# Another order for the opening of a fused two-layer kernel: loads, masks, weight copies and transpositions reordered, kernel rates on GpSimd, decays and factors behind the routed product

## The edit

On the sync queue the sequence lengths, the low-rank and router weights and the base weights are issued ahead of the second four groups of `x`; `b_t` gets a semaphore of its own. The rates (the exponentials of the convolution kernel) keep their range reduction on VectorE, and their polynomial goes to GpSimd, between the gathers of session weights 5 and 6; the gathers of 6 and 7 follow the phases. ScalarE copies the condition of groups 0 and 1 before the router weights, and copies the base weights in two halves; it does all four GELUs of step 2 after the second one, and a one-element GELU follows the sine activations. The tanh of g = 0 comes after the condition copies. VectorE makes four masks ahead of the first masked condition, and does the decays after `turned_lo(0)`. TensorE transposes step 1 before the first product of step 2, and runs the kernel factors behind `linear_base(0, 3)`. Two semaphore declarations are left out of the diff.

```diff
@@ -390,14 +391,14 @@
                          ).then_inc(s_idx, 16)
             for i in range(2, GPT):
                 sp.dma_start(x_sb[:, i, :], xg[i]).then_inc(s_x[i], 16)
+            sp.dma_start(seq_sb[:, :], seq_len.rearrange("(one b) -> one b", one=1).broadcast_to([P, B])).then_inc(s_seq, 16)
+            sp.dma_start(ar_t, low_router_t.rearrange("(k p) n -> p k n", p=P)).then_inc(s_ar, 16)
+            sp.dma_start(wb_t, w_base_t.rearrange("(k p) o -> p k o", p=P)).then_inc(s_wb, 16)
             sp.dma_start(kai[:, :], bass.AP(tensor=a_im.tensor, offset=0, ap=[[0, 2], [NST, C], [1, NST]])).then_inc(s_kai, 16)
-            sp.dma_start(seq_sb[:, :], seq_len.rearrange("(one b) -> one b", one=1).broadcast_to([P, B])).then_inc(s_seq, 16)
-            sp.dma_start(kc[0:C, :, :], c_ri).then_inc(s_kci, 16)
-            sp.dma_start(ar_t, low_router_t.rearrange("(k p) n -> p k n", p=P)).then_inc(s_ar, 16)
             for i in range(GPT, 2 * GPT):
                 sp.dma_start(x_sb[:, i, :], xg[i]).then_inc(s_x[i], 16)
-            sp.dma_start(wb_t, w_base_t.rearrange("(k p) o -> p k o", p=P)).then_inc(s_wb, 16)
-            sp.dma_start(b_t, lora_b_t).then_inc(s_wb, 16)
+            sp.dma_start(b_t, lora_b_t).then_inc(s_bt, 16)
+            sp.dma_start(kc[0:C, :, :], c_ri).then_inc(s_kci, 16)
             sp.dma_start(bb_col[:, :], b_base_c).then_inc(s_bb, 16)
             sp.dma_start(clen_sb[:, :], conv_len.rearrange("(one b) -> one b", one=1).broadcast_to([P, B])).then_inc(s_clen, 16)
             sp.dma_start(perm_sb[:, :], perm_c).then_inc(s_l1, 16)
@@ -452,7 +453,7 @@
                     tok = slice(CPQ * B // 2 * i, CPQ * B // 2 * (i + 1))
                     sp.dma_start(y_rows[q][:, tok].rearrange("(k p) n -> p k n", p=P), y_tile(q)[:, :, tok]).then_inc(s_ys[q], 16)
 
-            sp.wait_ge(s_wbl, 1)
+            sp.wait_ge(s_wbl, 2)
             load_toeplitz(0)
             load_toeplitz(1)
             sp.wait_ge(s_hd, 2 * NG)
@@ -497,9 +498,22 @@
 
             G = nc.gpsimd
 
+            def kernel_rates():
+
+                pool.wait_ge(s_kx, 1)
+                frac, left = ks[:, 2, 0:NST + 1], ks[:, 1, 0:NST + 1]
+                for c in EXP_COEFFS[1:]:
+                    then(G.tensor_scalar(frac, frac, c, None, ALU.add))
+                    then(G.tensor_tensor(frac, frac, left, ALU.mult))
+                then(G.tensor_scalar(frac, frac, 1.0, None, ALU.add))
+                then(G.tensor_tensor(ke[:, :], frac, ksc[:, :].bitcast(F32), ALU.mult))
+                dt = ke[:, NST:NST + 1]
+                G.tensor_scalar(kre, ke[:, 0:NST], dt, stride_re[:, 0:1], ALU.mult, ALU.mult)
+                pool.wait_ge(s_kai, 16)
+                then(G.tensor_scalar(kim, kai[:, :], dt, stride_im[:, 0:1], ALU.mult, ALU.mult))
+
             def kernel_phases():
 
-                pool.wait_ge(s_kra, 1)
                 turns_of, left, part_of = ks[:, 4, 0:NST], ks[:, 5, 0:NST], ks[:, 3, 0:NST]
                 then(G.tensor_scalar(turns_of, kim, 1.0 / (4 * HALF_PI), ROUND, ALU.mult, ALU.add))
                 then(G.tensor_scalar(turns_of, turns_of, ROUND, None, ALU.subtract))
@@ -552,9 +566,12 @@
                 b = slice(BPT * g, BPT * (g + 1))
                 nc.gpsimd.tensor_tensor(u_lo[:, i, :, b], u[:, g % 2, i], u_hi[:, i, :, b], ALU.subtract).then_inc(s_ul, 1)
 
-            for i in range(4, 8):
+            for i in range(4, 6):
                 session_weights(i)
+            kernel_rates()
             kernel_phases()
+            for i in range(6, 8):
+                session_weights(i)
             kernel_poles()
             for i in range(8, 14):
                 session_weights(i)
@@ -668,19 +685,21 @@
             for m in range(2):
                 for r in range(4):
                     gelu(m, r)
+            for n in range(2):
+                cond_hi(n)
             act.wait_ge(s_ar, 16)
             nc.scalar.copy(ar_hi[:, :, :], ar_t).then_inc(s_wh, 1)
-            for n in range(2):
-                cond_hi(n)
-            act.wait_ge(s_wb, 32)
-            nc.scalar.copy(wb_hi[:, :, :], wb_t).then_inc(s_wh, 1)
-            for r in range(3):
-                gelu(2, r)
+            act.wait_ge(s_wb, 16)
+            nc.scalar.copy(wb_hi[:, 0:2, :], wb_t[:, 0:2]).then_inc(s_wh, 1)
             for n in range(2, 4):
                 cond_hi(n)
-            gelu(2, 3)
+            nc.scalar.copy(wb_hi[:, 2:4, :], wb_t[:, 2:4]).then_inc(s_wh, 1)
+            for r in range(4):
+                gelu(2, r)
+            act.wait_ge(s_bt, 16)
             nc.scalar.copy(b_hi[:, :], b_t).then_inc(s_wh, 1)
             kernel_turns()
+            nc.scalar.activation(tiny[:, :], bias_h[0:1, 0:1], ACT.Gelu)
             for g in range(NT - 1):
                 m = 2 * g + 2
                 if g == 2:
@@ -691,9 +710,12 @@
                     turned_hi(g)
                     gelu(m + 1, 0)
                 else:
-                    spread(g)
+                    if g == 1:
+                        spread(g)
                     for j in range(2):
                         cond_hi(2 * m + j)
+                    if g == 0:
+                        spread(g)
                     gelu(m + 1, 0)
                     turned_hi(g)
                 for r in range(1, 4):
@@ -736,6 +758,9 @@
             V.memset(skip_at[:, 0:NI - 1], 0.0)
             V.memset(skip_at[:, NI - 1:NI], 1.0)
             link(V.memset(skip_row[:, :, :], 0.0))
+            for i, v in enumerate((1.0, float(NJ))):
+                V.memset(stride_re[C * i:C * (i + 1), :], -v)
+                V.memset(stride_im[C * i:C * (i + 1), :], (1.0, -1.0)[i] * v)
             dve.wait_ge(s_cst, 1)
             link(V.tensor_scalar(chan_int[:, :], p_int[:, :], C - 1, None, ALU.bitwise_and))
             link(V.tensor_copy(chan_of_p[:, :], chan_int[:, :]))
@@ -778,30 +803,9 @@
                 link(V.scalar_tensor_tensor(tmp_r, tmp_k, -LN2_HI, z, ALU.mult, ALU.add))
                 link(V.scalar_tensor_tensor(tmp_r, tmp_k, -LN2_LO, tmp_r, ALU.mult, ALU.add))
                 V.tensor_scalar(dst_scale, tmp_k, 127.0, 2.0 ** 23, ALU.add, ALU.mult)
-                link(V.tensor_scalar(dst_p, tmp_r, EXP_COEFFS[0], None, ALU.mult))
-
-            def exp_steps(dst_p, tmp_r, coeffs):
-
-                for c in coeffs:
-                    link(V.scalar_tensor_tensor(dst_p, dst_p, c, tmp_r, ALU.add, ALU.mult))
+                V.tensor_scalar(dst_p, tmp_r, EXP_COEFFS[0], None, ALU.mult).then_inc(s_kx, 1)
 
             N1 = NST + 1
-
-            def kernel_rates():
-                dve.wait_ge(s_kin, 32)
-                exp_range(ks[:, 2, 0:N1], ksc[:, 0:N1], kz[:, :], ks[:, 0, 0:N1], ks[:, 1, 0:N1])
-                exp_steps(ks[:, 2, 0:N1], ks[:, 1, 0:N1], EXP_COEFFS[1:4])
-                picked_weights(1)
-                exp_steps(ks[:, 2, 0:N1], ks[:, 1, 0:N1], EXP_COEFFS[4:])
-                link(V.scalar_tensor_tensor(ke[:, :], ks[:, 2, 0:N1], 1.0, ksc[:, 0:N1].bitcast(F32), ALU.add, ALU.mult))
-                dt = ke[:, NST:N1]
-                for i, v in enumerate((1.0, float(NJ))):
-                    V.memset(stride_re[C * i:C * (i + 1), :], -v)
-                    ins = V.memset(stride_im[C * i:C * (i + 1), :], (1.0, -1.0)[i] * v)
-                link(ins)
-                V.tensor_scalar(kre, ke[:, 0:NST], dt, stride_re[:, 0:1], ALU.mult, ALU.mult)
-                dve.wait_ge(s_kai, 16)
-                V.tensor_scalar(kim, kai[:, :], dt, stride_im[:, 0:1], ALU.mult, ALU.mult).then_inc(s_kra, 1)
 
             def kernel_decays():
 
@@ -968,35 +972,32 @@
             picked_weights(0)
             dve.wait_ge(s_bm, 1)
             V.tensor_copy(bias_h[:, :], bank[4][:, 0:B // 2]).then_inc(s_bh, 1)
-            kernel_rates()
+            dve.wait_ge(s_kin, 32)
+            exp_range(ks[:, 2, 0:N1], ksc[:, 0:N1], kz[:, :], ks[:, 0, 0:N1], ks[:, 1, 0:N1])
+            picked_weights(1)
             dve.wait_ge(s_seq, 16)
             link(V.tensor_tensor(seq_part[:, :, :], seq_sb[:, :].rearrange("p (n b) -> p n b", b=BPG),
                                  quad_hot[:, :].unsqueeze(1).broadcast_to([P, NG, BPG]), ALU.mult))
             link(V.tensor_reduce(seq_col[:, :], seq_part[:, :, :], AX_X, ALU.add))
-            for n in range(2):
+            for n in range(4):
                 steps_mask(n)
             dve.wait_ge(s_b2, 16)
             cond_masked(0)
             cond_masked(1)
-            dve.wait_ge(s_wh, 1)
-            V.tensor_tensor(ar_lo[:, :, :], ar_t, ar_hi[:, :, :], ALU.subtract).then_inc(s_wl, 1)
             for n in range(4, 6):
                 weights(n)
             cond_lo(0)
-            cond_lo(1)
-            for n in range(2, 4):
-                steps_mask(n)
             cond_masked(2)
             cond_masked(3)
-            dve.wait_ge(s_wh, 2)
-            V.tensor_tensor(wb_lo[:, 0:2, :], wb_t[:, 0:2], wb_hi[:, 0:2, :], ALU.subtract).then_inc(s_wbl, 1)
```

(40 more changed lines are left out.)

## The program it belongs to

```python
def cond0(x, session_ids, channel_counts, seq_lens, W_sess, b_sess, W2, b2):
    xm = x * cmask[:, :, None]
    h = gelu(einsum('bct,bch->bht', xm, W_sess[session_ids]) + b_sess[session_ids][:, :, None])
    return (einsum('bht,hs->bst', h, W2) + b2[None, :, None]) * tmask[:, None, :]

def ffn0(x, W_base, b_base, W_router, A, B):             # 8 experts, top 2, rank 16
    base = xf @ W_base.T + b_base
    rw, sel = top_k(xf @ W_router.T, 2)
    w = einsum('tk,tke->te', softmax(rw), one_hot(sel, 8))
    return base + einsum('ter,te,eor->to', einsum('td,erd->ter', xf, A), w, B) * 2.0

def cond1(u, length, log_dt, C, log_A_real, A_imag, D):   # long convolution, masked
    dt = exp(log_dt); A = -exp(log_A_real) + 1j * A_imag; dtA = A * dt[:, None]
    Cs = Cc * (exp(dtA) - 1.0) / A
    K = 2.0 * einsum('hn,hnl->hl', Cs, exp(dtA[:, :, None] * arange(512))).real
    return (causal_conv(u * mask, K) + u * mask * D[:, None]) * mask

x = x + ffn0(cond0(x, ...), ...)
x = x + ffn1(cond1(x, ...), ...)                          # heads: up, gelu, down, permuted
```

## Baseline

| what | before |
|---|---|
| median of 3 runs | 185.99 us |
| the profiled execution's own time | 186.13 us |
| its span in the profile | 184.3 us |
| PE (TensorE) busy | 161.8 us, 88% |
| DVE (VectorE) busy | 125.8 us, 68% |
| ACT (ScalarE) busy | 81.3 us, 44% |
| POOL (GpSimd) busy | 74.5 us, 40% |
| PE busy, 20 to 25 / 25 to 30 / 30 to 35 us | 3.58 / 4.68 / 3.11 us |
| granted TensorE clock, 35 to 40 us | 0.66 |
| chain that ended last | PE 61%, DVE 10%, ACT 9%, issue 5%, DMA 5%, SPq 4% |

### One profiled run, no edit

The page is one execution under the profiler, slowest core; times in us unless marked ns, Lnnn a source line. Parts: engine busy times, 40 slices in busy tenths (PEclk is TensorE's granted clock), DMA queues, the critical chain, the costliest instruction groups (busy, mean ns, idle before and its releaser), DMA issues.

```text
span 184.3 us, 4191 instructions
## 1 busy us (share of the span) xinstructions
PE 161.8 (88%) x1649; PEld 86.2 (47%) x1660; DVE 125.8 (68%) x330; ACT 81.3 (44%) x118; POOL 74.5 (40%) x106
## 2 busy tenths in 40 slices
PE   7857798699999999999999999899989998989710
PEld 2413644236545445456338455899956442112100
DVE  4989699949758999696465724643576479888510
ACT  0496972625062632621463014200056548999800
POOL 3478782766120034200053007002778077873430
PEclk9999999889999999999999999999999999999985
DMA  3999998000156000660189999996899959999460
GB/s 95 260 335 323 396 370 185 6 14 0 34 198 229 5 0 23 208 231 4 14 247 345 353 380 359 351 383 214 260 294 370 401 161 309 370 329 363 183 274 2
DMA packets 32179, 40.90 MB, mean 222 GB/s; under 512 B 6592, under 2 KB 24160, under 8 KB 32160
## 3 DMA queue, kind: packets, MB, share of 16 engines
q1 hardware_dynamic: 27464, 27.55, 45.3%
q0 software_dynamic: 3968, 12.98, 19.7%
q10 hardware_dynamic: 728, 0.10, 0.3%
HBM read 27.96 MB, written 12.66 MB: 220 GB/s over the span
## 4 chain that ended last, share of the span: by engine, by line
PE 61%; DVE 10%; ACT 9%; issue 5%; DMA 5%; SPq 4%; ACTq 1%; POOL 1%; DVEq 0%
PE duo L1212 20%; PE duo L1370 11%; PE duo L1391 6%; PE duo L1221 6%; ACT hid L721 5%; DMA u_lo<-in_lora_b_t 5%; ACT hid L622 3%; PE duo L1187 3%; PE duo L1163 3%; PE duo L1402 3%; PE duo L1172 2%; PE duo L1151 2%; DVE c_lo L840 1%; PE duo L1197 1%; DVE tmask L1102 1%
## 5 line engine op out<-in xcount | busy, mean ns | idle before, releaser
L1212 PE MATMUL duo<-c_hi,wb 128*128 128x512 f16 x128 | 42.7, 389 | 0.8 <-issue 0.2
L721 ACT ACTIVATE hid<-duo 128x1024 f32<-128x1024 f32 x32 | 31.0, 1021 | 27.3 <-PE duo L1391 26.2
L553 POOL TENSOR_TENSOR u_lo<-u,u_hi 128x512 bf16<-128x512 f32 x15 | 17.3, 1170 | 57.2 <-ACT u_hi L648 57.2
L622 ACT ACTIVATE hid<-duo,bias_h 128x512 f32<-128x512 f32 x32 | 19.8, 691 | 17.1 <-PE duo L1151 17.1
L1212 PEld LDWEIGHTS duo<-c_hi,wb 128*128 128x128 f16 (+1 forms) x128 | 12.8, 100 | 17.3 <-issue 4.8
L1212 PE MATMUL duo<-c_lo,wb 128*128 128x512 bf16 x53 | 20.4, 384 | 0.0
L952 DVE SCALAR_TENSOR_TENSOR u<-duo,bb_col,u 128x512 f32<-128x512 f32 x16 | 11.4, 744 | 10.8 <-PE duo L1221 10.8
L1402 PE MATMUL duo<-hid,down_sb 128*32 128x512 f32 x128 | 17.0, 605 | 1.0 <-ACT hid L721 1.0
L648 ACT CAST u_hi<-u 128x512 f16<-128x512 f32 x16 | 9.7, 624 | 16.0 <-DVE u L952 15.8
L485 POOL DMA_INDIRECT w_raw<-in_w_sess,row_w x12 | 13.2, 1100 | 7.5 <-DVE row_w L759 4.5
L1391 PE MATMUL duo<-tmask,c_t 32*128 32x512 f16 (+1 forms) x192 | 13.2, 377 | 2.7 <-ACT hid L721 1.9
(11 more groups left out here) (209 smaller groups left out, 301.8 us busy)
## 6 DMA issues: line engine op xcount, KB each, us to landing
x_sb<-in_x SPq DMA_DIRECT2D x16, 256.0 KB, 7.8
u<-in_x_steps SPq DMA_DIRECT2D x4, 1024.0 KB, 7.8
x_rows<-u SPq DMA_DIRECT2D x8, 512.0 KB, 5.8
x_sb<-k_rev SPq DMA_DIRECT2D x16, 256.0 KB, 5.7
toep<-k_rev SPq DMA_DIRECT2D x8, 256.0 KB, 4.7
y_rows<-c_hi SPq DMA_DIRECT2D x4, 512.0 KB, 5.1
toep<-in_w_base_t SPq DMA_DIRECT2D x1, 1024.0 KB, 8.0
ph<-k_rev SPq DMA_DIRECT2D x4, 256.0 KB, 5.7
```

Source lines behind the costliest of these rows:

```text
L553: nc.gpsimd.tensor_tensor(u_lo[:, i, :, b], u[:, g % 2, i], u_hi[:, i, :, b], ALU.subtract).then_inc(s_ul, 1)
L622: nc.scalar.activation(hid0[:, (4 * m + r) % 8, :], cond_banks(m)[r][:, :], ACT.Gelu, bias=bias_h[:, 4 * m + r:4 * m + r + 1]).then_inc(s_ ...
L721: nc.scalar.activation(hid1[:, 2 * v % 8:2 * v % 8 + 2, :], ps_u(v)[:, :, :], ACT.Gelu).then_inc(s_ug, 1)
L1212: mm(acc[:, :], w[:, k, P * i:P * (i + 1)], c[:, g % 2, k, :], start=(k == 0 and w is wb_hi and c is c0_hi), stop=False, skip_group_check= ...
```

## Forecast, written ahead of the run

The prediction took TensorE to bound the kernel (161.8 us busy of 184.3), with only the opening improvable. From 186.0 us it took 4.0 for the reorder and 0.6 for the clock, added 0.8 for waits: 182.2 us, range 180.0 to 184.8.

## Timing with the edit

The edit cost 1.7% of the run time.

The changed kernel took 190.98 us, the median of 6 runs (187.84 to 191.6 us), and the kernel before 185.89 us (184.91 to 187.37 us, 6 runs). The ratio, with its 95% interval, is 1.0169 [1.0107, 1.0232]: slower, though the interval doesn't settle whether by more or less than 2%. It rests on the two fastest runs of the changed kernel (187.84 and 189.42 us, granted clock 0.960 and 0.957), since the four others lie over 1.5% above the fastest (clock 0.942 to 0.949).

A forecast was written before the change was run, and what follows sets the result against it.

The forecast's parts named there:

- a saving on the clock: Ten matmuls behind the routed product's transposition, at granted clock 0.66: a denser TensorE may save half of 1.2 us; 0.6 us counted.
- The reorder's own worth: Opening, up to group 3: the new order, walked with the durations of before, saves about 4 us.
- the transposition of group 2: TensorE's opening: this transposition should run near 24.8 us instead of 28.0 us.
- The late gathers: Session weights 6 and 7, issued after the rates near 23 us, may hold the group 3 product by up to 1 us.
- The rates on GpSimd: Rates moved off VectorE: about sixteen GpSimd operations at 0.37 us and their links, 6 to 7 us.
- The stall before the factors: Kernel factors may wait up to 1 us for GpSimd's gain, ending near 41 us; 0.8 us charged together with the gathers.
- The forecast's way to a loss: Late gathers and late gain land last before groups 3 and 4, each about 3 us late: 187 us.

## Afterwards

### Why the prediction was wrong

The forecast was 182.2 us (180.0 to 184.8); the kernel took 190.98 us.

**Main cause: the order of the loads, 3.4 of the 5.1 us by the medians.** The 1 MB of base weights was issued ahead of the second four groups of x. With that order put into the kernel before and nothing else, it went from 185.72 to 189.18 us (1.0255 [1.0159, 1.0351]). With only the base weights put back in the changed kernel it took 187.53 us, and with the whole old order 187.63 us, against 190.98 us; the fastest two of the changed kernel's six runs (187.84 and 189.42 us) lie among those, so the size of the share is less sure than its direction. In the profiles the first product of group 3 started at 33.35 us before, at 36.41 us with the change and at 34.09 us with the change and the old load order. The forecast counted no term for the loads: it walked the new order of the work with the durations of before, and so took every load as landed when it was needed. That is the step that failed. Measured, the 512 bytes of the second bias landed 10.04 us after their issue and held the first GELU to 13.70 us (8.79 us before), the rates' inputs held VectorE for 3.55 us, and TensorE, behind VectorE, stood for 3.09 us. The load issued right behind the base weights took 4.03 us to be issued instead of 0.57 us.

**The clock turned an idle opening into a slow one.** Behind that idle time the granted clock was 0.80, 0.50 and 0.68 in the stretches from 10 to 25 us (1.00 before). On the chain, two second products and a transposition took 2.07 + 1.94 + 1.91 = 5.9 us, where the kernel before has 1.09 + 1.22 + 1.09 = 3.4 us for them: 2.5 us. The forecast had only a saving on the clock, half of 1.2 us. The stretch from 35 to 40 us did go from 0.66 to 1.00, but a second profile of the unchanged kernel, 184.88 us, also has 1.00 there, so that gain can come without the change.

**The reorder's own worth was over-sized.** It was put at 4 us, with the transposition of group 2 at 24.8 instead of 28.0 us. It started at 32.82 us. With the old load order put back, and with ScalarE's wait for the second bias and VectorE's wait for the rates' inputs taken out of the way of the first GELUs, the clock was full to 30 us and it started at 26.63 us, 1.2 us ahead of the second profile of the unchanged kernel (27.85 us). That is the most that any run here shows of the 3.2 us forecast for this step.

**The late gathers cost nothing in the changed kernel.** The rates on GpSimd were put at 6 to 7 us and measured 6.9 us (12.57 to 19.50 us). The gather of session weight 6 was put near 23 us and came at 23.48 us, which is luck: the rates started 3.0 us later than with the old load order (9.59 us), where the gather went out at 20.47 us. The forecast allowed up to 1 us for VectorE waiting on these gathers, and charged 0.8 us for them and the next item together; neither in the changed kernel nor with the old load order did it wait. A wait of 2.90 us came only in the run described above, with both waits out of the way, whose own edit had moved the rates back to 11.36 us and the gather to 24.89 us. The forecast's way to a loss, both late gathers and a late gain at about 3 us each, 187 us, is therefore not the way the loss came.

**The stall before the factors** was put at up to 1 us and measured 1.28 us. GpSimd's gain, which starts behind the moved decays (41.88 us), was to end near 41 us and ended at 48.76 us; with the old load order it ended at 46.28 us and TensorE waited 1.27 us. Behind the stall the clock was 0.66 from 50 to 55 us (1.00 before).

**What stays open.** With the old load order 1.9 us of loss remain (187.63 against 185.72 us). In its profile 0.7 us of them are lost ahead of the first product of group 3, with the first GELU at 11.48 us instead of 8.8 us and the half clock behind it, 1.0 us between the first products of groups 3 and 4, with the stall before the factors, and 0.2 us later. No experiment took either part away: with the decays two steps earlier the stall went, but a 2.19 us wait in front of group 4 came and the kernel took 190.59 us; with the two waits for small loads out of the way the clock was full in the opening, but a 2.87 us wait came and the kernel took 189.16 us. It is also open why the small loads land later in the changed kernel even with the old load order (first GELU at 11.48 and 12.15 us against 8.79 and 8.81 us), and what held the sync queue's issues, so that it moved less between 6 and 9 us (489 packets against 940).

### What to carry to other kernels

In an opening where all loads compete, the landing times of the small ones belong in the sum as terms of their own: a 1 MB load issued some 3 us earlier (at 5.08 instead of 8.34 us) cost 3.4 us here, and what waited were loads of 512 bytes to 32 KB. Look at how long each load takes to be issued as well as to land. Price an idle TensorE twice, once for the wait and once for the lower clock behind it (3.09 us idle, then 2.5 us more on the chain). When work goes to an engine off the path, ask what that engine was about to issue: here the gathers behind the rates held VectorE for 2.90 us in one run, as soon as the rest of the opening was quick.

### What the runs showed of the hardware

GpSimd's subtractions could hold a short VectorE operation until a whole run of three had ended, not one. In the kernel before, two subtractions start at 44.32 and 45.48 us, and a mask (0.34 us alone) issued at 44.54 us took 1.12 us, so it was held by the first alone. In the two runs with the decays placed earlier, three subtractions followed each other for 3.38 us. One mask took 3.41 us. One 64-column product took 4.23 us, of which 0.8 us passed before the first subtraction, while GpSimd was at a gather's issue and a memset. In the changed kernel a 64-column product of 0.2 us took 2.88 us, off the path. Each of the three ended less than 0.2 us behind the last subtraction. By the Trainium skill, "SBUF — State Buffer", section "Who interferes with whom", VectorE and GpSimd share a pair of ports that one instruction holds whole while the other engine blocks. The traces agree that it is a full block, but its length here was that of up to three GpSimd instructions in a row. What let VectorE in after the first of two, and not after the first of three, is not shown.

The time to landing of the same small load varied with the kernel, and perhaps from execution to execution: the first GELU, where it waited for the second bias, started at 10.44, 10.96, 11.48, 12.15, 13.07 and 13.70 us in six kernels that issued that load at the same 3.6 us.
